# Issuing TensorE's matmuls of more than 64 rows as column tiles of 32

### Which function is being tuned?

```python
# layer 0: expand, depthwise 5x5 with weights mixed for each sample, gate, project
out  = silu(bn1(einsum('oc,bchw->bohw', exp_w, x)))            # 96 -> 576 channels
kern = einsum('be,eckl->bckl', rw, dw_w)
out  = silu(bn2(depthwise5x5_per_sample(out, kern)))
out  = out * sigmoid(silu(out.mean((2, 3)) @ se_w1.T + se_b1) @ se_w2.T + se_b2)[:, :, None, None]
x    = x + bn3(einsum('boc,bchw->bohw', einsum('be,eoc->boc', rw, pw_w), out))
# layer 1: selective scan over 784 positions, 768 channels x 16 states
xc   = silu(depthwise3x3(x @ W_in)); xl = concat([xc, xc, flip(xc), flip(xc)])
dt, Bm, Cm = split(xl @ W_x); delta = softplus(dt @ W_delta + b_delta)
h    = exp(delta_t * A) * h + (delta_t * u_t) * B_t            # the recurrence
y_t  = sum_n(h * C_t) + D * u_t
x    = x + (layernorm(y1 + y2 + y3 + y4) * silu(z)) @ W_out
# layer 2: FFT mixer (as cosine and sine matmuls) and an 8-bit FFN
# layer 3: attention without softmax, and an 8-bit FFN
```

### What does the change do?

The helper through which nearly all matmuls go cuts the weights by columns. Where the weights have more than 64 rows, each call becomes one matmul for each 32 columns (the last one narrower where the columns are no multiple of 32), all reading the same moving data and writing neighbouring rows of the same output. Weights of up to 64 rows are issued whole, as before. Calls of 32 columns stay as they are; 64 columns become 2 matmuls, 96 become 3, 97 to 128 become 4.

```diff
             def mm(out, lhsT, rhs, start=True, stop=True):
-                return pe.matmul(out, lhsT, rhs, start=start, stop=stop)
+
+                columns, width = lhsT.shape[-1], 32 if lhsT.shape[0] > 64 else 128
+                for c in range(0, columns, width):
+                    part = slice(c, min(c + width, columns))
+                    last = pe.matmul(out[part, :], lhsT[:, part], rhs, start=start, stop=stop)
+                return last
```

### What did one profiled run look like?

The page is one execution under the profiler, slowest core; times in us unless marked ns, Lnnn a source line. Parts: engine busy times, 40 slices in busy tenths (PEclk is TensorE's granted clock), DMA queues, the critical chain, the costliest instruction groups (busy, mean ns, idle before and its releaser), DMA issues.

```text
span 22362.4 us, 342165 instructions
## 1 busy us (share of the span) xinstructions
PE 18712.8 (84%) x100834; PEld 6877.1 (31%) x100834; DVE 18678.0 (84%) x17938; ACT 15625.7 (70%) x21098; POOL 8082.4 (36%) x5893
## 2 busy tenths in 40 slices
PE   5888888888888888888888888888888888888887
PEld 1333333333333333333333333333333333333332
DVE  4888888888888888888888888888888888888887
ACT  3777767777677677777776777777767777777675
POOL 1333333333333333333333333333333333333332
PEclk8889899898898998988988989899999898998898
DMA  6555555555555555555554555555555555555552
GB/s 149 144 134 143 139 137 142 136 144 136 133 143 136 140 142 135 145 138 133 144 143 133 142 137 142 139 137 138 143 133 143 139 141 140 137 142 138 135 142 78
DMA packets 1418346, 3082.83 MB, mean 138 GB/s; under 512 B 207811, under 2 KB 786695, under 8 KB 1407858
## 3 DMA queue, kind: packets, MB, share of 16 engines
q1 hardware_dynamic: 1372146, 2992.85, 51.9%
q10 hardware_dynamic: 44032, 64.26, 1.1%
HBM read 2796.25 MB, written 221.51 MB: 135 GB/s over the span
## 4 chain that ended last, share of the span: by engine, by line
PE 45%; issue 17%; DVE 17%; ACT 14%; DMA 2%; POOL 2%; ACTq 1%; DVEq 1%; SPq 0%; POOLq 0%
PE bank L582 17%; PE state_sum L582 12%; PE pair L582 11%; DVE state L1391 8%; PE scan_sum L582 4%; ACT work L927 4%; DVE drive L1244 3%; DVE work L1244 2%; ACT L927 2%; DVE delta L1244 2%; DMA rep<-expanded_images 1%; ACT decay L927 1%; ACT du L927 1%; POOL drive L1586 1%; ACT decay_even L927 1%
## 5 line engine op out<-in xcount | busy, mean ns | idle before, releaser
L1586 POOL TENSOR_TENSOR drive<-du,Bb 128x784 f32<-128x784 f32 x3072 | 5692.5, 1853 | 13699.7 <-DVE drive L1244 13697.0
L582 PE MATMUL state_sum<-state,fold 128*64 128x392 f32 x24576 | 5500.4, 575 | 1067.1 <-DVE state L1391 1064.1
L1391 DVE TENSOR_TENSOR_SCAN state<-decay_even,drive 128x784 f32<-128x784 f32 x3072 | 5500.2, 1790 | 118.6 <-ACT decay_even L927 4.5
L1391 DVE TENSOR_TENSOR_SCAN state<-decay,drive 128x784 f32<-128x784 f32 x3072 | 5546.0, 1805 | 12.2 <-issue 12.0
L927 ACT ACTIVATE decay_even<-delta,alog 128x784 f32<-128x784 f32 x3072 | 2821.4, 918 | 3006.5 <-DVE state L1391 2991.0
L1244 DVE TENSOR_TENSOR prod<-state_sum,Cb 128x784 f32<-128x784 f32 x3072 | 2952.2, 961 | 2187.1 <-PE state_sum L582 2184.8
L582 PE MATMUL scan_sum<-prod,fold 128*64 128x392 f32 x12288 | 2990.7, 568 | 1452.4 <-DVE prod L1244 1448.8
L582 PE MATMUL bank<-rep,taps 120*32 120x392 f32 x30720 | 2979.8, 515 | 105.8 <-DMA rep<-expanded_images 45.6
L582 PEld LDWEIGHTS state_sum<-state,fold 128*64 128x64 f32 x24576 | 1686.7, 152 | 4413.9 <-issue 2238.9
L927 ACT ACTIVATE decay<-delta,alog 128x784 f32<-128x784 f32 x3072 | 2889.3, 941 | 114.3 <-issue 71.4
L921 ACT ACT_TABLE_LOAD x1707 | 2190.1, 1283 | 394.6 <-issue 369.0
(11 more groups left out here) (170 smaller groups left out, 18134.1 us busy)
## 6 DMA issues: line engine op xcount, KB each, us to landing
Bb<-bc_rows SPq DMA_DIRECT2D x3072, 392.0 KB, 4.4
rep<-expanded_images SPq DMA_DIRECT2D x3840, 168.0 KB
Cb<-bc_rows SPq DMA_DIRECT2D x3072, 196.0 KB, 3.6
expanded_images<-image SPq DMA_DIRECT2D x1152, 112.0 KB, 2.5
rep<-conv_in_images SPq DMA_DIRECT2D x1152, 112.0 KB, 4.0
dwo<-in_pww SPq DMA_DIRECT2D x65, 1152.0 KB, 6.6
conv_in_images<-image SPq DMA_DIRECT2D x384, 112.0 KB, 2.6
xc<-xc ACTq DMA_DIRECT2D x384, 98.0 KB, 2.3
```

What stands on the lines that cost most here:

```text
L582: return pe.matmul(out, lhsT, rhs, start=start, stop=stop)
L1391: v.tensor_tensor_scan(state[:, j % STATES, :], DP[:, 0:L] if j % 2 == 0 else decay[:, j // 2 % DECAYS, :], drive[:, j % 2, :], 0.0, ALU.m ...
L1586: pool.tensor_tensor(drive[:, j % 2, :], du[:, 2 * s + r, :], Bb[:, b % BSLOTS, :], ALU.mult).then_inc(drive_r.sem, 1)
```

### How long did it take before?

| what | value |
|---|---|
| median time (3 runs, 22375.63 to 22423.18) | 22401.76 us |
| profiled execution: its own time | 22364.54 us |
| profiled execution: span | 22362.4 us |
| PE busy | 18712.8 us (84%), 100834 matmuls |
| PE weight loads busy | 6877.1 us (31%), 100834 |
| DVE busy | 18678.0 us (84%) |
| ACT busy | 15625.7 us (70%) |
| mean granted TensorE clock | 0.897 |
| chain that ended last | PE 45%, issue 17%, DVE 17%, ACT 14% |

### Faster or slower?

Faster: a run takes 3.0% less time than it did.

The changed kernel takes 21732.71 us (median of 4 runs, 21714.28 to 21742.41), against 22401.79 us for the kernel before: a ratio of 0.9701, with a 95% interval of 0.9684 to 0.9718. That is 669 us or 3.0% less. The profiled execution took 21742.41 us, with a span of 21740.2 us.

What follows compares the result with a forecast made beforehand. TensorE and VectorE were taken to bound the kernel together; 1.2 ms of shape changes, mostly removed, less 0.1 to 0.3 ms nets PE about 1.0 ms, about 60% reaching the end: 22400 - 600 = 21800 us, between 21250 and 22420.

Steps and rivals of the forecast that it cites:

- What bounds the kernel: Whole kernel: TensorE and VectorE bound it together, both busy 84% of the span, so PE's savings count only in part.
- The equal waits: Between PE and VectorE: PE waits 2.5 ms for VectorE, and VectorE's `prod` waits 2.2 ms for `state_sum`.
- Streaming gains nothing: Taps and `state_sum` on PE: the whole array is in use either way, 1.47 us for 16 instructions, 1.36 for 8.
- The price of one change: PE stepping between tile shapes: about 0.11 us each, 48 x 64 x 3.5 times, 1.2 ms, most of it removed.
- three distances between starts: PE group steps: lone `scan_sum` ahead of taps 0.81 us, taps ahead of `state_sum` 1.47, `state_sum` ahead of `expT` 1.36.
- 0.04 us: `state_sum` ahead of `expT`, both 64 columns wide: the extra carried without a shape change, 1.36 - 1.32 us.
- The charge for twice the instructions: Cosine and sine matmuls of 192 columns on PE: need about 40 ns per instruction, may lose 0.1 to 0.3 ms.
- net 1.0 ms: PE time: about 1.0 ms saved after the loss on short matmuls, about 60% of it reaching the end.
- The way to the other side: PE: shape changes free, short matmuls at 83 ns, adding 0.9 ms there, 0.5 at the end; slower had chance 0.17.
- the 0.15 us at a group's edge: Steps between PE groups of different shapes: about 0.15 us more each, which the slower case called refilling that stays.

### Why was the prediction right?

**The cause.** The kernel takes 669 us less (0.9701 of before) because TensorE changes its tile shape 1853 times instead of 10273 times in the launch. PE was busy 1181 us less for 8420 changes fewer, 0.14 us each, or an estimated 0.125 us without the part of the granted clock, which was 0.902 in the mean instead of 0.897. A change held up the next start by 0.10 us (422 ns instead of 322 after a matmul of 392 columns). The rest is for first weights that nothing hides: their load began 2 ns ahead of the matmul after a change, and 327 ns ahead of it within a shape.

**That it is the changes, and not the narrow matmuls,** was shown from both sides. Splitting only the weights of up to 64 columns left 7103 changes and gained 188 us; splitting only the wider ones left 9964 and gained 113 us; both together gained 669 us, more than twice the sum, as only both together let the neighbours have one shape. Of the 113 us an unknown part is the clock (0.905 instead of 0.898). And in the changed kernel, a one-column matmul ahead of each of the 3072 folds cost 112 us in the common shape; one more of 64 rows by 32 columns brought that to 490 us over that kernel in the medians, 1.9% by the ratios, and one of 64 rows by 128 columns in place of the common one to 850 us over it, slower than before the change, at a granted clock of 0.888 instead of 0.899.

**Narrow weights have a part of their own.** With only the weights of more than 64 columns split, and nearly as many changes as before, a cosine group went from 1473 to 1431 ns. The first round after a change takes 353 ns with weights of 32 columns, 380 with 64, 407 with 96 and 433 with 128; a weight load takes 109, 136, 163 and 190 ns, so both rise by about 27 ns for each 32 columns. The same group took 1300 ns with the whole change: 42 ns for its own narrow weights, and 131 ns more once its neighbours had its shape.

**What bounds the kernel.** The prediction held that TensorE and VectorE bound it together, so that PE's savings count only in part, about 60%. 669 us of the end for 1181 us of PE are 57%. VectorE waited 552 us less for the fold of the states; PE's idle time rose by 559 us. Other ratios of end to PE were 47% (188 of 400 us, narrow weights only), 40% (113 of 286 us, wide only) and 67% (850 of 1272 us, with the cost put right ahead of the fold that VectorE waits for). The equal waits that the prediction named say that a part is lost, not which; with ratios from 40 to 67% in these runs, 57 so near to 60 is in part luck.

**Streaming gains nothing.** It held. Two rounds of 392 columns take 1.34 us between starts in the new kernel, for the folds in four tiles of 32 columns (1341 ns) as for the taps (1335 ns). The fold in two tiles of 64 columns took 1368 ns before where the group behind it had the same shape, with some 50 ns of it in the first round, after the change of shape in front.

**The price of one change: right in kind, a little undersized.** The prediction read 0.11 us from three distances between starts, and counted 10752 changes in the launch, 1.2 ms, most of which go. There were 10273, of which 8420 went, at 0.14 us as measured and an estimated 0.125 us at one clock. The groups lost 0.10 to 0.15 us each. The prediction took off, as no part of the price, 0.04 us that it saw at a fold followed by a group of the same shape. But a change stood in front of that fold, and its first round took 380 ns instead of some 327, as its 64-column weights were loaded in the open. So the 0.04 us was part of what a change costs.

**The charge for twice the instructions: a miss.** The prediction set 0.1 to 0.3 ms against the gain, for cosine and sine matmuls of 192 columns that would need some 40 ns for each instruction. They kept that pace: a group of four, 32 instructions instead of 8, took 1300 ns (lower quartile) instead of 1473, or 40.6 ns each, which is its streaming time (8 instructions one after the other start 163 ns apart before). With 97 moving columns a group of 56 instructions took 1197 ns, 21 ns each, instead of 1371 ns for 14. The Trainium skill, in "TensorEngine Tiling (Array Packing)", Instruction Overhead, gives about 60 cycles of overhead for each matmul; here none of it shows at the group's pace, with four tiles side by side. The 8-bit feed-forward matmuls did get dearer, 255.6 to 294.5 us and 164.2 to 173.1 us of busy time by form, about 48 us in all; why was not tried.

**The sum.** Fewer changes went than the 1.2 ms counted, at a dearer price, and the two offset each other: 8420 x 0.14 us is again 1.18 ms, of which an estimated 0.13 ms is the clock. The charge taken off for the short matmuls did not come. So PE saved 0.18 ms more than the net 1.0 ms forecast, and at 57% instead of 60% reaching the end, 21733 us came out where 21800 was forecast. That the number is so close owes something to these offsets; the direction and the cause do not.

**The way to the other side** was that changing the shape is free, that the 0.15 us at a group's edge is a refill that stays, and that short matmuls run at 83 ns each, for 22900 us. None of its three conditions holds: a change held up the next start by 100 ns, `scan_sum` fell from 809 to 661 ns, and the short matmuls ran at 40.6 ns.

**What stays open.** Why the granted clock differed between the kernels (0.888 to 0.908 in the means), and whether the change or the added matmuls moved it; and so how much of the 113 us with only wide weights split is the clock, and how much the narrower weights.

### What carries over to other kernels?

Where TensorE works through an interleaving of small groups, count how often neighbours differ in tile shape (counted here as rows up to 32, 64 or 128 and columns up to 32, 64 or 128), and price it by the distance between starts with and without a change. If one form can't be widened, narrow the others to it: splitting weights into 32 columns cost no streaming time here as long as the tiles run side by side, down to 97 moving columns. Split all the groups that alternate or none, since one that keeps another shape between the others takes away most of the gain: the two halves gained 188 and 113 us, both together 669. Where a gain is a few hundred us of PE's time, look at the granted clock of both kernels before it is put down to a cause.

### What was unexpected of the hardware?

- A change of the rows alone (128 to 64, with weights of 32 columns) costs about as much as one of the columns: 752 us of PE for 6144 of them and 3072 short matmuls, which is 0.09 to 0.12 us each.
- A matmul of one column in another shape, with weights of 64 x 128, costs about 0.4 us of PE in all: 1272 us for 3072 of them over the same matmul in the common shape, and 397 ns at the full clock. In the common shape it is nearly hidden, 213 us for 3072, or 0.07 us each.
- Within a stretch of one shape the next group's weights were loaded 327 ns ahead of its first matmul, and after a change of shape 2 ns ahead of it. Each 32 columns of those weights then added about 27 ns to the first round.
- The extra instructions were nearly free: 188074 matmuls instead of 100834, each with its weight load, and the weight loads' busy time fell from 6877.1 to 6618.0 us.
